# Cross-attention of a fused decoder layer: a third probability buffer, and a different order of transposes, weight sums and POOL rounding

## The edit

- `prob` has three buffers instead of two, so the exponentials of unit u wait for the transposes of unit u - 3 instead of u - 2.
- `transposes(0)` goes ahead of the values' last block (`context_values(5)`), and `transposes(12)` and half of an output product go ahead of tile 0's output projection.
- The second set of FFN weight sums goes from before `transposes(2)` to after `transposes(3)`, into bank 7, with its `f_mean`.
- On ScalarE `f_scan(13)` goes ahead of `exp(2)`, and `pt_copy(12)` ahead of `exp(14)`; on VectorE `pt_copy(0)` goes ahead of tile 1's query split, and `pt_copy(12)` ahead of `x2_sum(0)`.
- On POOL, pieces 13 and 14 are rounded before the first `token_root`, and after each `token_root` POOL waits until VectorE has done `x2_scale` (L1004) before it rounds the next pieces.

```diff
--- before.py
+++ after.py
@@ -56,9 +56,9 @@
 F_ROUND = [F_SLOT[:n].count(slot) for n, slot in enumerate(F_SLOT)]
 F_BEFORE = [max([m for m in range(n) if F_SLOT[m] == F_SLOT[n]], default=None) for n in range(4 * NF)]
 Q_ORDER = tuple(range(16))
-Q_ON_POOL = (0, 1, 2, 3, 4, 5, 11, 12, 6, 7, 8, 9, 10, 13, 14, 15)
+Q_ON_POOL = (0, 1, 2, 3, 4, 5, 11, 12, 6, 7, 13, 14, 8, 9, 10, 15)
 LO_ON_POOL = (3, 5, 9, 11, 13, 15, 17, 18)
-PT_SLOTS = 4
+PT_SLOTS, PROB_SLOTS = 4, 3
 SPLIT = [n for n, p in enumerate(PIECES) if p[0] not in ("wq", "wo")]
 
 
@@ -153,7 +153,7 @@
         tab, qk_raw, qk_sin, qk_cos = (rv[n] for n in ("tab", "qk_raw", "qk_sin", "qk_cos"))
 
 
-        ra = region(37120,
+        ra = region(37632,
                     [("xn", [TT, NT, D], F32)],
                     [("pad_h", [128, 17664 // 4], F32), ("h_g", [TT, NT, HID], F32)],
                     [("pad_s", [128, 4 * (T + TT)], F32), ("nrm", [TT, 2, H, DV], F32)],
@@ -163,7 +163,7 @@
                     [("pad_q", [128, (37120 - 2 * 4096) // 4], F32), ("wq_f", [128, 2, PIECE], F32)],
                     [("xn2", [TT, NT, D], F32), ("yt", [128, KC, T], F32)],
                     [("o_f", [128, KC, T], F32), ("cn", [TT, 2, D], F32), ("cr", [TT, 2, D], F32), ("xq_t", [128, KC, T], BF16),
-                     ("cout", [TT, 2, D], F32), ("prob", [TT, 2, SC], F32), ("pt", [ST, PT_SLOTS, 2, 3 * TT], F32)])
+                     ("cout", [TT, 2, D], F32), ("prob", [TT, PROB_SLOTS, SC], F32), ("pt", [ST, PT_SLOTS, 2, 3 * TT], F32)])
         xn, s_f, xt_hi, xt_lo, qk_f, v_f, dmat, nrm, wq_f = (
             ra[n] for n in ("xn", "s_f", "xt_hi", "xt_lo", "qk_f", "v_f", "dmat", "nrm", "wq_f"))
         xn2, yt, prob, pt, o_f = (ra[n] for n in ("xn2", "yt", "prob", "pt", "o_f"))
@@ -345,7 +345,7 @@
             return P[:TT, bank:bank + 2, :].rearrange("p b n -> p (b n)")[:, 0:SC]
 
         def sums_at(k):
-            return P[:, O_BANK, 2 * T:2 * T + NF] if k else P[:, 3, 0:NF]
+            return P[:, 7, 2 * T:2 * T + NF] if k else P[:, 3, 0:NF]
 
         def pt_copied(u, half):
 
@@ -575,11 +575,13 @@
                 pool.tensor_tensor(cs[:, t, 18:19], cs[:, t, 16:17], mhalf[:TT, 0:1], ALU.pow).then_inc(f_rstd[t], 1)
 
             token_root(0)
-            f_quant(Q_ON_POOL[12])
-            f_quant(Q_ON_POOL[13])
-            f_quant(Q_ON_POOL[14])
+            pool.wait_ge(f_vec[0], 3)
+            f_quant(8)
+            f_quant(9)
             token_root(1)
-            f_quant(Q_ON_POOL[15])
+            pool.wait_ge(f_vec[1], 3)
+            f_quant(10)
+            f_quant(15)
             pool.wait_ge(f_bias, 16)
             for t in range(NT):
                 pool.wait_ge(x2_done, t + 1)
@@ -691,9 +693,9 @@
             def exp(u):
                 h, t = UNITS[u]
                 act.wait_ge(max_done, u + 1)
-                if u >= 2:
-                    act.wait_ge(pt_full, 2 * u - 2)
-                act.activation(prob[:, u % 2, :], score_row(u), ACT.Exp, bias=negmax[:, t, h:h + 1], accum_out=rsum[:, t, h:h + 1]).then_inc(exp_done, 1)
+                if u >= PROB_SLOTS:
+                    act.wait_ge(pt_full, 2 * (u - PROB_SLOTS) + 2)
+                act.activation(prob[:, u % PROB_SLOTS, :], score_row(u), ACT.Exp, bias=negmax[:, t, h:h + 1], accum_out=rsum[:, t, h:h + 1]).then_inc(exp_done, 1)
 
             def pt_copy(u):
                 act.wait_ge(pt_full, 2 * u + 2)
@@ -712,11 +714,11 @@
 
             y_copy(0)
             bv_copy(NST - 2)
-            in_order((f, 9), (y_copy, 1), (f, 10), (q_split, 0), (f, 11), (f, 12), (exp, 0), (exp, 1), (q_split, 1), (exp, 2), (f, 13), (bv_copy, NST - 1),
+            in_order((f, 9), (y_copy, 1), (f, 10), (q_split, 0), (f, 11), (f, 12), (exp, 0), (exp, 1), (q_split, 1), (f, 13), (exp, 2), (bv_copy, NST - 1),
                      (f, 14), (exp, 3), (f, 15), (exp, 4), (f_sign, 0), (pt_copy, 3), (exp, 5), (o_copy, 0), (exp, 6), (f_sign, 1),
                      (pt_copy, 5), (exp, 7), (o_copy, 1), (exp, 8), (f_sign, 2), (pt_copy, 7), (exp, 9), (o_copy, 2), (f_sign, 3), (exp, 10), (f_sign, 4),
                      (pt_copy, 9), (exp, 11), (o_copy, 3), (exp, 12), (f_sign, 5), (pt_copy, 11), (r_copy, 0), (exp, 13),
-                     (exp, 14), (f_sign, 6), (f_sign, 7), (pt_copy, 12), (pt_copy, 13), (exp, 15), (o_copy, 5), (pt_copy, 14), (pt_copy, 15), (o_copy, 6), (r_copy, 1))
+                     (pt_copy, 12), (exp, 14), (f_sign, 6), (f_sign, 7), (pt_copy, 13), (exp, 15), (o_copy, 5), (pt_copy, 14), (pt_copy, 15), (o_copy, 6), (r_copy, 1))
             table(ACT.Gelu)
 
             def x_quant(t):
@@ -962,16 +964,17 @@
             row_max(0)
             row_max(1)
             row_max(2)
+            pt_copy(0)
             q_split(1, (0, 1))
-            pt_copy(0)
             row_max(3)
             pt_copy(1)
             row_max(4)
-            f_mean(1)
             pt_copy(2)
             for u in range(3, 12):
                 row_max(u + 2)
                 pt_copy(u)
+                if u == 3:
+                    f_mean(1)
                 if u == 9:
                     sums_inverse(0)
             on_norm(0)
@@ -1062,7 +1065,7 @@
                 dve.scalar_tensor_tensor(cout[:, t, :], P[:TT, FY_BANK[t], :], cs[:, t, 40:41], cout[:, t, :], ALU.mult, ALU.add).then_inc(f_y, 1)
 
 
-            in_order((x2_sum, 0), (pt_copy, 12), (x2_stats, 0), (x2_var, 0), (row_max, 15), (pt_copy, 13), (x2_shift, 0), (x2_scale, 0),
+            in_order((pt_copy, 12), (x2_sum, 0), (x2_stats, 0), (x2_var, 0), (row_max, 15), (pt_copy, 13), (x2_shift, 0), (x2_scale, 0),
                      (sums_inverse, 1), (pt_copy, 14), (pt_copy, 15), (x_max, 0), (x_clip, 0), (x_inverse, 0), (x_scales, 0), (on_norm, 1), (on_last, 1),
                      (r_low, 0), (x2_sum, 1), (x2_stats, 1), (x2_var, 1), (x2_shift, 1), (hidden_max, 0, 0), (x2_scale, 1), (x_max, 1), (x_clip, 1),
                      (x_inverse, 1), (x_scales, 1), (x_round, 1), (hidden_max, 0, 1), (hidden_max, 0, 2), (hidden_max, 0, 3), (r_low, 1))
@@ -1284,14 +1287,16 @@
                         pe.wait_ge(bv_done, NST)
                     else:
                         pe.wait_ge(*pt_copied(*pt_before(u, half)))
+                    if (u, half) == (4, 0):
+                        pe.wait_ge(wf_scale, 4)
                     for s in range(3 * half, 3 * half + 3):
-                        m = pe.transpose(P[:ST, pt_bank(u, half), (s % 3) * TT:(s % 3 + 1) * TT], prob[:, u % 2, s * ST:(s + 1) * ST], idn[:TT, :TT])
+                        m = pe.transpose(P[:ST, pt_bank(u, half), (s % 3) * TT:(s % 3 + 1) * TT], prob[:, u % PROB_SLOTS, s * ST:(s + 1) * ST], idn[:TT, :TT])
                     m.then_inc(pt_full, 1)
 
             def cross_outputs(g, half):
                 c, _ = GROUPS[g]
                 if half == 0:
-                    pe.wait_ge(*((wf_scale, 4) if g == 0 else outputs_read(g - 1)))
+                    pe.wait_ge(*((b_q_lo, 2 * NT) if g == 0 else outputs_read(g - 1)))
                 o = slice((g % 2) * TT, (g % 2 + 1) * TT)
                 for j in range(2):
                     pe.wait_ge(*pt_copied(2 * g + j, half))
@@ -1326,25 +1331,26 @@
             cross_scores(1)
             queries(1, (2, 3))
             cross_scores(2)
+            transposes(0)
             context_values(NST - 1)
-            transposes(0)
             cross_scores(3)
             transposes(1)
             cross_scores(4)
-            pe.wait_ge(b_q_lo, 2 * NT)
-            weight_sums(1)
             transposes(2)
             cross_outputs(0, 0)
             for u in range(3, 12):
                 cross_scores(u + 2)
                 transposes(u)
+                if u == 3:
+                    pe.wait_ge(*pt_copied(2, 1))
+                    weight_sums(1)
                 if u == 11:
                     turned_sums(0)
                 cross_outputs((u - 2) // 2, u % 2)
             cross_scores(14)
-            cross_projection(0, range(KC))
             transposes(12)
             cross_outputs(5, 0)
+            cross_projection(0, range(KC))
             cross_scores(15)
             transposes(13)
             cross_outputs(5, 1)
```

## What the kernel has to compute

```python
x = x + retention(layernorm(x), w_qkv, w_gated, w_proj, decay)      # 8 heads, 64 / 128 wide
x = x + cross_attention(layernorm(x), ctx, Wq, Wk, Wv, Wo, bo)
x = x + ffn(layernorm(x), w1, b1, w2, b2, gamma, beta)

def cross_attention(x, context, Wq, Wk, Wv, Wo, bo):                # 8 heads, 64 wide
    sim = jnp.einsum('bihd,bjhd->bhij', q, k) * 64 ** -0.5          # 224 x 750 per head
    attn = jax.nn.softmax(sim, axis=-1)
    return jnp.einsum('bhij,bjhd->bihd', attn, v).reshape(B, Nq, 512) @ Wo + bo

def ffn(x, w1, b1, w2, b2, gamma, beta):
    h = qlinear(layernorm(x, gamma, beta), w1, b1)
    return qlinear(gelu(h), w2, b2)

def qlinear(x, w, b):
    sx = 127.0 / clip(max(abs(x), axis=-1), EPS);  xq = clip(round(x * sx), -128, 127)
    sw = 1.0 / clip(mean(abs(w)), EPS);            wq = clip(round(w * sw), -1, 1)
    return xq @ wq.T / (sx * sw) + b
```

## Baseline

| | before |
|---|---|
| device time, median of 3 | 190.91 us (189.57 to 206.01) |
| profiled execution: device time, span of its slowest core | 190.03 us, 188.2 us |
| busy: PE, DVE, ACT, POOL | 171.3, 117.8, 112.5, 73.6 us |
| chain that ended last, by engine | PE 66%, DMA 11%, ACT 9%, DVE 7%, POOL 2% |
| ... by line | among others: DMA f_raw<-in_w_ffn 7%, PE L1301 4%, PE L1288 4%, DVE cn L1004 3% |
| exponentials, L696 ACT x16 | busy 14.1 us, idle before them 12.4 us, 8.9 of it released by the transposes, L1288 |
| transposes of probabilities, L1288 PE x96 | busy 15.0 us, idle before them 6.8 us |

### Profiler output for the unedited kernel

The page is one execution under the profiler, slowest core; times in us unless marked ns, Lnnn a source line. Parts: engine busy times, 40 slices in busy tenths (PEclk is TensorE's granted clock), DMA queues, the critical chain, the costliest instruction groups (busy, mean ns, idle before and its releaser), DMA issues.

```text
span 188.2 us, 3073 instructions; the slowest of 8 cores (186.8 to 188.2 us)
## 1 busy us (share of the span) xinstructions
PE 171.3 (91%) x1118; PEld 139.3 (74%) x1118; DVE 117.8 (63%) x232; ACT 112.5 (60%) x195; POOL 73.6 (39%) x78
## 2 busy tenths in 40 slices
PE   7989999999999999999999499999966699869792
PEld 7979999779997888777997378888554565346560
DVE  1479789998233699427167436778578614985741
ACT  4347863367368836961695945797364183577920
POOL 3840694578412844001166242059049000931200
PEclk9999999999999999999999759999999669978999
DMA  5999999979999999999374479999940003000003
GB/s 141 237 305 320 300 341 245 260 270 286 292 327 309 282 213 307 283 295 387 78 218 192 123 211 336 256 295 132 248 170 2 3 0 111 0 0 0 3 0 98
DMA packets 12879, 37.08 MB, mean 197 GB/s; under 512 B 1976, under 2 KB 3776, under 8 KB 12864
## 3 DMA queue, kind: packets, MB, share of 16 engines
q1 hardware_dynamic: 12832, 36.88, 67.6%
q10 hardware_dynamic: 32, 0.00, 0.0%
HBM read 34.08 MB, written 0.47 MB: 184 GB/s over the span
## 4 chain that ended last, share of the span: by engine, by line
PE 66%; DMA 11%; ACT 9%; DVE 7%; POOL 2%; issue 2%; SPq 1%; POOLq 0%; DVEq 0%; ACTq 0%
PE psum L70 12%; PE psum L72 12%; PE psum L71 12%; DMA f_raw<-in_w_ffn 7%; PE psum L1301 4%; PE psum L1249 4%; DMA w_raw<-in_w_split 4%; PE psum L1288 4%; ACT w_q L655 3%; PE psum L1402 3%; DVE cn L1004 3%; PE psum L1167 3%; PE psum L1176 2%; PE psum L1271 2%; PE psum L1383 2%
## 5 line engine op out<-in xcount | busy, mean ns | idle before, releaser
L503 POOL TENSOR_TENSOR w_lo<-w_raw,w_hi 128x1024 fp32r<-128x1024 f32 (+1 forms) x8 | 19.9, 2500 | 22.5 <-ACT w_hi L605 22.5
L605 ACT ACTIVATE w_hi<-w_raw 128x1024 fp32r<-128x1024 f32 (+2 forms) x20 | 20.1, 1014 | 12.3 <-DMA w_raw<-in_w_split 12.2
L786 DVE TENSOR_TENSOR w_lo<-w_raw,w_hi 128x1024 fp32r<-128x1024 f32 (+1 forms) x12 | 17.1, 1424 | 8.7 <-ACT w_hi L605 8.7
L696 ACT ACTIVATE prob<-psum,small 112x750 f32<-112x750 f32 x16 | 14.1, 885 | 12.4 <-PE psum L1288 8.9
L920 DVE TENSOR_REDUCE small<-psum 112x1 f32<-112x750 f32 x16 | 14.9, 939 | 10.3 <-PE psum L1275 10.2
L1288 PE MATMUL psum<-idn,prob 112*125 112x112 f32 x96 | 15.0, 295 | 6.8 <-DVE pt L927 3.1
L1288 PEld LDWEIGHTS psum<-idn,prob 112*125 112x125 f32 x96 | 13.3, 206 | 8.8 <-issue 6.1
L548 POOL TENSOR_SCALAR f_raw<-f_raw,wq_inv 128x1024 f32<-128x1024 f32 x12 | 13.4, 1118 | 15.0 <-DMA f_raw<-in_w_ffn 14.8
L72 PE MATMUL psum<-xt_hi,w_lo 128*128 128x224 f32 x64 | 17.7, 276 | 0.0
L70 PE MATMUL psum<-xt_hi,w_hi 128*128 128x224 f32 x64 | 17.6, 276 | 0.0
L71 PE MATMUL psum<-xt_lo,w_hi 128*128 128x224 f32 x64 | 17.6, 274 | 0.0
(11 more groups left out here) (172 smaller groups left out, 428.3 us busy)
## 6 DMA issues: line engine op xcount, KB each, us to landing
f_raw<-in_w_ffn SPq DMA_DIRECT2D x28, 512.0 KB, 9.1
w_raw<-in_w_split SPq DMA_DIRECT2D x19, 512.0 KB, 8.1
w_raw<-in_w_ffn SPq DMA_DIRECT2D x4, 512.0 KB, 9.4
tab<-in_xpos SPq DMA_DIRECT2D x2, 896.0 KB, 10.1
k_o<-k_e SPq DMA_DIRECT2D x8, 187.5 KB, 9.2
wq_f<-in_w_split SPq DMA_DIRECT2D x2, 512.0 KB, 11.6
dmat<-pw_scr SPq DMA_DIRECT2D x1, 784.0 KB, 10.3
w_raw<-in_w_split SPq DMA_DIRECT2D x2, 384.0 KB, 5.5
```

Source lines behind the costliest of these rows:

```text
L503: pool.tensor_tensor(flat(w_lo, n), flat(w_raw, n), raw(flat(w_hi, n)), ALU.subtract).then_inc(w_lo_pool, 1)
L605: act.activation(flat(w_hi, n), flat(w_raw, n), ACT.Copy).then_inc(w_hi_done, 1)
L696: act.activation(prob[:, u % 2, :], score_row(u), ACT.Exp, bias=negmax[:, t, h:h + 1], accum_out=rsum[:, t, h:h + 1]).then_inc(exp_done, 1)
L786: dve.tensor_tensor(flat(w_lo, n), flat(w_raw, n), raw(flat(w_hi, n)), ALU.subtract).then_inc(w_lo_dve, 1)
```

## Forecast, written ahead of the run

No engine is full; chains of waits between PE, ScalarE and VectorE set the end, in two places. 3.5 + 3 + 1 + 0.5 = 8 us, less about 0.8 for the FFN: 190.9 - 7.2 = 183.7 us, range 180.3 to 187.3.

## Timing with the edit

New time over old: 0.9495, so faster.

| | before | after |
|---|---|---|
| device time, median of 4 | 190.59 us (189.57 to 206.01) | 182.63 us (179.46 to 196.71) |
| ratio of device times, after to before | | 0.9495, 95% interval 0.9328 to 0.9661 |
| profiled execution: device time, span of its slowest core | 190.03, 188.2 us | 179.46, 177.7 us |

The ratio leaves out the executions in which the cores of one die ran longer than the rest (206.01 us before, 183.44 and 196.71 us after), which is why it stands for more (9.6 us of 190.6) than the medians do (8.0 us).

A forecast was written before the change was run, and what follows sets the result against it.

The forecast's parts named there:

- 3.5 us at the start of the attention units: Start of the attention units: with sums two units on and a third buffer, unit 4 starts 3 to 4 us earlier.
- 3 + 1 + 0.5 us around the layer norms: Layer norms: 3 us counted at tile 0, 1 as part of the half clock may stay, 0.5 from tile 1's scale step.
- 0.8 us that the FFN would take up: FFN: its unchanged chains of VectorE and ScalarE take up about 0.8 us of the gain.
- each unit costs PE what it did from there: Attention from unit 4 on: PE's cost per unit stays as before, so the 3 to 4 us gain is kept.
- The third buffer: Start of the attention units: with the sums moved and a third buffer, unit 4 waits for neither; no separate size given.
- The 3 us of the step: Tile 0's layer norm: L1004 takes 3.80 us while POOL rounds, against 0.75 on L999; the change takes out 3 us.
- The 2 us of waiting for the root: Tile 0's layer norm: POOL rounds two late pieces for 2.37 us before the root; up to 2 us of waiting goes.
- The way to the other side: FFN: late roundings delay ScalarE's signs; three 1.2 us roundings and colder PE clock end at 192; slower given 0.02.

## Afterwards

### Why the prediction was right, and where its sum was off

The prediction was 183.7 us, 7.2 us less than before, from two places: 3.5 us at the start of the attention units, and 3 + 1 + 0.5 us around the layer norms, less 0.8 us that the FFN would take up. Measured were 182.63 us as the median and, by the ratio 0.9495 (0.9328 to 0.9661), 9.6 us. The time lay within 180.3 to 187.3, and both places were the ones where time went, but none of the three sizes held. From the first cross scores to the last VectorE step the eight cores took 10.4 us less on the mean: 6.3 of them before unit 12's exponentials (forecast 3.5), 3.1 from there to tile 1's FFN input (forecast 4.5), and 1.0 behind it (forecast 0.8 the other way). That the total is no further off is partly luck, since the second miss offsets half of the first.

**The start of the units: right place, one link missed, term too small.** It was read that PE stood until the last FFN scan was done before it made the sums and the transposes of unit 2, and that unit 4's exponentials began late for that. Two causes were at work. In the kernel before, unit 2's exponentials stood 2.13 us for the transposes of unit 0, which PE made only after the values' last block, and the last scans stood behind them on ScalarE. The prediction did not price this link. With the sums alone put back ahead of unit 2's transposes, the last scan ended 2.1 us earlier than before and unit 4 began as early as in the kernel after, 10.4 us behind the first cross scores against 14.8 before; but PE stood 1.51 us again and the kernel took 184.91 us. What the place of the sums costs is paid behind unit 4: 3.1 us over the eight cores, up to unit 12. The other moves and the third buffer together are worth as much again: up to the exponentials of unit 12 the cores took 35.1 us before and 28.7 after. The exponentials of unit 5 followed those of unit 4 by 3.53 us in the kernel before (114.20 against 110.67 us, with the clock granted at 0.50 until 112), and by 2.23 us after (110.11 against 107.88, at full clock); the statement that each unit costs PE what it did from there was wrong for the first of them.

**The third buffer: one of two ways to the same thing.** The prediction let unit 4 wait for neither the sums nor the buffer. With two buffers and everything else as changed, the kernel took 180.68 us, a ratio to before of 0.946 (0.9373 to 0.9547), as with three: the transposes now come in time for two. With the sums back and three buffers, unit 4 was in time too, although unit 2's transposes ended 1.35 us after its exponentials had begun. So either was enough for unit 4. Two buffers with the sums in their old place, and a third buffer on the kernel before, were not run.

**The layer norms: right, mechanism shown, size too large.** It was read from one row that VectorE's scale step took 3.80 us because POOL was rounding, where the same form took 0.75. Holding POOL back until the step is done gives 0.75 us; taking the hold away alone, with the order of the pieces kept, gives 2.62 us on tile 0 and 2.70 on tile 1, and 187.69 us for the kernel, a ratio of 0.9825 (0.9744 to 0.9906), so over 6 of the 9.6 us are lost. That is the main single cause of the outcome: without the hold the rest of the change is worth 3.3 us. The hold with the old order of the pieces was not run. The traces show the mechanism in three more ways: the long step ends about 0.5 us after POOL's last rounding, whether it stood behind one, two or three; beside the same kind of rounding the row maxima and copies that read PSUM keep their 0.92 to 0.94 and 0.50 us; and where VectorE's step started just first, it was POOL's rounding that took 1.62 instead of 1.12 us. The Trainium skill, on the page "SBUF — State Buffer", section "Who interferes with whom", states that a VectorE instruction with two SBUF inputs contends with a GpSimd instruction that reads SBUF, and that the one that starts later blocks fully instead of sharing. The traces agree with the blocking, 3.80 against 0.75 us; they add that on all eight cores of the kernel before VectorE did not get in between roundings issued back to back, but stood through all three. The 3 us of the step did not come off the time in full: PE's wait ahead of unit 15's transposes, 3.11 us on the core that was read, was 2.2 us on the mean of the cores and fell to 0.91. The 2 us of waiting for the root were there on two cores of eight (2.5 and 2.6 us); on the others the root waited 0.5 to 0.8 us.

**The gains of the two parts do not add up.** The prediction made one sum for the whole change, and its terms are not what the parts are worth alone. The POOL part alone gave 187.76 us, 3.0 less than before; all the rest without it 188.76, ratio 0.9897 (0.9839 to 0.9954), 2.0 less; together they give 9.6. Averaged over the cores from first to last instruction it is 3.9 and 2.5 us, and 10 together. The place is the end of the attention: from unit 12's exponentials to the last transposes the cores took 16.5 us before and 14.7 with the POOL part alone, but 19.0 with everything except it, and 14.7 with all. So the POOL part is worth 1.84 us there in the old order and 4.35 in the new one. In the new order VectorE's variance comes 1.6 us later behind unit 12's exponentials (10.9 against 9.3), and POOL, which in its old order rounds two late pieces ahead of the root, makes it wait 1.2 us more on the mean, since those pieces came only 3.3 us earlier where the attention came 6.3 us earlier. The long step on VectorE thus falls fully ahead of unit 15's transposes, and the half clock follows the longer wait (on the slowest core PE stood 5.71 us, and the granted clock was 0.50 from 145 to 150 us). How the 1.6 us divide among the moves of the order stays open; putting the projection back, on the kernel after, brought the variance to 9.9 us.

**The FFN: the 0.8 us went the other way.** It was assumed that unchanged chains there would take up part of the gain. From tile 1's input on, the cores took 19.2 us before and 18.2 after. The shorter scale step of tile 1 (0.75 against 1.61 us) cut PE's wait ahead of that input's transposes from 1.69 to 0.81 us, and on no core did the clock fall behind it as it had on five of eight before (18.2 us each after; before 18.2 to 18.3 on three cores and 19.5 to 19.8 on five).

**The way to the other side did not happen.** Roundings that come late were to make ScalarE wait for the signs. POOL did idle 3.65 and 1.83 us, but the sign of piece 8 began right behind ScalarE's own work (147.31 us, 7.6 us after its rounding began).

### What to carry to other kernels

When one instruction form of the engine on the path has two durations (here 0.75 against 3.4 to 3.8 us), look in every core's trace for what runs beside the long one; a wait that holds the off-path engine for the length of a short step can be worth more than its idle time. Put work that depends on late DMAs behind the small steps that others wait for: an earlier start elsewhere need not bring the data earlier by as much (3.3 of 6.3 us here), and what a part of the change is worth alone says little of what it is worth with the rest. Before adding a buffer, see whether the consumer merely comes late in its program; with the order changed, two buffers did as well as three. Read a wait back to its first cause: the wait that shows in front of unit 4 began, in half, in front of unit 2.

### What the runs showed of the hardware

On all eight cores of the kernel before, VectorE, once it stood behind a rounding of POOL, stood through three of them in a row (1.11 us, and two more in 2.20 us, back to back) and finished 0.54 us after the last. It did not take its turn between two. There is one exception in the runs: on one core of the kernel without the holds, where a step of VectorE had started 0.09 us ahead of POOL's first rounding, VectorE's next step began during that rounding, took 1.41 us, and was done 0.99 us before the second one ended.

The clock can fall on one core and stay on another behind nearly the same waits. In the kernel after, PE waited 0.91 us ahead of the last transposes on all eight cores, and from there to tile 0's FFN input four cores took 6.0 us and the others 7.5 to 9.1. Stretches of cores 0 and 2 of the kernel after (us, then PE, PEld, DVE, ACT, POOL busy, granted clock, DMA share, GB/s):

```profile
140.00:145.00 5.00, 4.09 (x50) 3.28 (x49) 3.29 (x10) 2.56 (x5) 2.40 (x2) 1.00 0.01 3
```

```profile
140.00:145.00 5.00, 4.28 (x36) 3.56 (x38) 2.27 (x8) 1.26 (x3) 2.16 (x2) 0.66 0.01 3
```

Core 0 did 50 matmuls in this stretch at full clock, core 2 36 at 0.66, between the two levels of 1.2 and 2.4 GHz as a mean. Up to 3 us of the time of a core hang on which of the two it gets, and a single run's slowest core should be read with that in mind.
